# Moving the first late groups' column loads beside the last blocks, with own columns asked for four groups ahead and two more buffers for the last layer's finished columns

## The edit

- Last stage: the 34 early groups are spread over 128 blocks and not over 131, so none lies behind the last three. The columns of the first three late groups are asked for at the blocks 123, 125 and 129 (before: one beside a block, two behind all blocks), and the first two of them are activated behind blocks 129 and 130 (before: both behind block 130). The first late group's sum takes the area of the early groups (`fin_ps`), the next two the areas of the last two blocks in the order in which those come free.
- Layers 1 and 2: a group's own columns are asked for as soon as ScalarE has used the group one earlier in that buffer, four groups ahead of the loop instead of three.
- Last layer: finished columns go alternately to the two buffers of `agg` and to the two of `rows`, which that layer does not use otherwise, so ScalarE waits for the store of four groups ago and not of two.

```diff
--- before.py
+++ after.py
@@ -239,8 +239,18 @@
         def pen_in_of(layer, g):
             return pen_in[g % 2], 16 * ((layer - 1) * uses(g % 2, 2) + g // 2 + 1)
 
+
+        def agg_of(layer, g):
+            if layer == LAYERS - 1 and g % 4 >= 2:
+                return rows[:, g % 2, :, :].rearrange("p a d -> p (a d)").rearrange("p (k f) -> p k f", k=KD)
+            return agg[:, g % 2, :, :]
+
         def agg_out_of(layer, g):
-            return agg_out[g % 2], 16 * (layer * uses(g % 2, 2) + g // 2 + 1)
+            if layer < LAYERS - 1:
+                return agg_out[g % 2], 16 * (layer * uses(g % 2, 2) + g // 2 + 1)
+            if g % 4 >= 2:
+                return row_out[g % 2], 16 * ((LAYERS - 1) * uses(g % 2, 2) + g // 4 + 1)
+            return agg_out[g % 2], 16 * ((LAYERS - 1) * uses(g % 2, 2) + g // 4 + 1)
 
         def row_out_of(layer, g):
             return row_out[g % 2], 16 * (layer * uses(g % 2, 2) + g // 2 + 1)
@@ -341,7 +351,7 @@
 
                     def store_cols(g):
                         sp.wait_ge(agg_ready[layer], 2 * g + 2)
-                        sp.dma_start(agg_cols[layer][g, :, :], agg[:, g % 2, :, :].rearrange("p k f -> p (k f)")).then_inc(agg_out[g % 2], 16)
+                        sp.dma_start(agg_cols[layer][g, :, :], agg_of(layer, g).rearrange("p k f -> p (k f)")).then_inc(agg_out_of(layer, g)[0], 16)
 
                     if not one:
                         for g in range(FILLS):
@@ -353,9 +363,10 @@
                             load_pen(g)
                     for g in range(NG):
                         if not one:
-                            if g + FILLS < NG:
-                                sp.wait_ge(i_full[layer], g + 1)
-                                load_own(g + FILLS)
+                            for ahead in ([FILLS, FILLS + 1] if g == 0 else [g + FILLS + 1]):
+                                if ahead < NG:
+                                    sp.wait_ge(i_full[layer], ahead - FILLS + 1)
+                                    load_own(ahead)
                             if g + 2 < NG:
                                 sp.wait_ge(z_ready[layer], 2 * g + 2)
                                 load_pen(g + 2)
@@ -372,7 +383,7 @@
                     if layer == 0 and LAYERS > 2:
                         sp.wait_ge(w_t, 2)
                         load_weights(2)
-                    for g in (NG - 2, NG - 1):
+                    for g in range(NG - 2 if more else NG - 4, NG):
                         sp.wait_ge(*agg_out_of(layer, g))
 
                 sort()
@@ -513,18 +524,21 @@
                             act.wait_ge(sum_ready[layer], 2 * g + m + 1)
                             if m == 0:
 
-                                if g >= 2:
-                                    if more:
-                                        act.wait_ge(row_turned[layer], g - 1)
+                                if g >= 2 and more:
+                                    act.wait_ge(row_turned[layer], g - 1)
                                     act.wait_ge(*agg_out_of(layer, g - 2))
+                                elif g >= 4:
+                                    act.wait_ge(*agg_out_of(layer, g - 4))
+                                elif g >= 2:
+                                    act.wait_ge(*row_out_of(layer - 1, NG - 1 - (NG - 1 - g) % 2))
                                 elif not one:
                                     act.wait_ge(row_turned[layer - 1], NG)
 
                                     act.wait_ge(*agg_out_of(layer - 1, NG - 1 - (NG - 1 - g) % 2))
-                            nc.scalar.activation(agg[:, b, m, :], summ[:, b, m, :], ACT.Relu,
+                            nc.scalar.activation(agg_of(layer, g)[:, m, :], summ[:, b, m, :], ACT.Relu,
                                                  accum_out=sums[:, 0, m, g:g + 1]).then_inc(agg_ready[layer], 1)
                             act.wait_ge(agg_ready[layer], 2 * g + m + 1)
-                            nc.scalar.activation(sq[:], agg[:, b, m, :], ACT.Square, accum_out=sums[:, 1, m, g:g + 1]).then_inc(sq_ready[layer], 1)
+                            nc.scalar.activation(sq[:], agg_of(layer, g)[:, m, :], ACT.Square, accum_out=sums[:, 1, m, g:g + 1]).then_inc(sq_ready[layer], 1)
 
                     if not one:
                         act.wait_ge(bn_ready, layer)
@@ -973,10 +987,10 @@
             last_block = BLOCKS + (1 if REST else 0) - 1
             shapes = [(P, R)] * BLOCKS + ([(REST // RR, RR)] if REST else [])
 
-            after_block = [(g + 1) * (last_block + 1) // SLOTS - 1 for g in range(SLOTS)]
+            after_block = [(g + 1) * (last_block - 2) // SLOTS - 1 for g in range(SLOTS)]
             groups_after = [[g for g in range(SLOTS) if after_block[g] == n] for n in range(last_block + 1)]
 
-            loads_after, acts_after = [[[g for g in range(SLOTS + 1) if (after_block + [last_block + 2])[g] - ahead == n] for n in range(-ahead, last_block + 1)]
+            loads_after, acts_after = [[[g for g in range(SLOTS) if after_block[g] - ahead == n] for n in range(-ahead, last_block + 1)]
                                        for ahead in (5, 2)]
 
             late_groups = range(SLOTS, NG)
@@ -1009,7 +1023,8 @@
 
             def sum_of(g):
 
-                return [fin_ps, *(ps[:, 0:G, :] for ps in sum_ps)][(g - SLOTS + 1) % 3 if g >= SLOTS else 0]
+                areas = [fin_ps, sum_ps[1 - last_block % 2][:, 0:G, :], sum_ps[last_block % 2][:, 0:G, :]]
+                return areas[(g - SLOTS) % 3 if g >= SLOTS else 0]
 
             def rows_of(g):
                 if SLOTS <= g < SLOTS + NX:
@@ -1069,8 +1084,10 @@
                         else:
                             load_rows(SLOTS + n + NX - 3 - last_block)
                         load_groups(n)
-                    for g in (SLOTS + 1, SLOTS + 2):
-                        load_cols(g)
+
+                        for g, beside in ((SLOTS, last_block - 7), (SLOTS + 1, last_block - 5), (SLOTS + 2, last_block - 1)):
+                            if n == beside:
+                                load_cols(g)
                     for n in (last_block - 1, last_block):
                         credit(n)
                         load_rows(SLOTS + n + NX - 1 - last_block)
@@ -1120,11 +1137,11 @@
                     def add_group(g):
                         pe.wait_ge(slot_in[g % AHEAD], 16 * (g // AHEAD) + 16)
                         pe.wait_ge(act_ready, g + 1)
-                        if SLOTS <= g < SLOTS + 2:
-                            pe.wait_ge(y_b, PAIRS * (last_block + 1))
-                        if g >= SLOTS + 2:
+                        if SLOTS < g <= SLOTS + 2:
+                            pe.wait_ge(y_b, PAIRS * (last_block + g - SLOTS - 1))
+                        if g > SLOTS + 2:
                             pe.wait_ge(y_f, g - 2)
-                        elif 0 < g < SLOTS:
+                        elif 0 < g <= SLOTS:
                             pe.wait_ge(y_f, g)
                         for q in range(0, G, 2):
                             nc.tensor.matmul(sum_of(g)[:, q:q + 2, :].rearrange("p r d -> p (r d)"), ident[:],
@@ -1240,7 +1257,8 @@
                         for g in groups_after[n]:
                             of_group(g)
                         activate_ahead(n)
-                    activate(SLOTS + 1)
+                        if last_block - 2 < n:
+                            activate(SLOTS + n - last_block + 1)
                     for g in late_groups:
                         of_group(g)
                         if g + 2 < NG:
```

## The computation

```python
for l in range(3):
    xi = x[src]; xj = x[dst]
    e = relu((xj - xi) @ thetas[l].T + xi @ phis[l].T)
    agg = segment_max(e, src, num_segments=N)
    agg = where(agg < -1e30, 0.0, agg)
    mu = agg.mean(axis=0); var = agg.var(axis=0)
    x = relu((agg - mu) * rsqrt(var + 1e-5) * gammas[l] + betas[l])
out = layernorm(x_input + x)
```

## The kernel as it stood

| what | value |
|---|---|
| time, median of three | 2383.72 us (2382.07 to 2390.25) |
| the profiled execution's own time | 2384.03 us |
| its span | 2382.3 us |
| TensorE busy | 1928.9 us (81%), 8736 matmuls |
| VectorE busy | 1762.3 us (74%) |
| ScalarE busy | 1591.5 us (67%) |
| GpSimd busy | 1347.8 us (57%) |
| DMA traffic over the span | 599.88 MB, mean 252 GB/s |
| granted TensorE clock, mean | 0.939 |

### Its profile

How to read it: one execution, slowest core, us unless ns; L and a number is a source line. 1 busy time by engine, 2 the same in 40 slices (tenths; PEclk the granted TensorE clock), 3 DMA queues, 4 the chain that set the end, 5 groups by cost and what they waited for, 6 DMA issues and landing times. The chain is left out here.

```text
span 2382.3 us, 29881 instructions
## 1 busy us (share of the span) xinstructions
PE 1928.9 (81%) x8736; PEld 1371.8 (58%) x8770; DVE 1762.3 (74%) x4001; ACT 1591.5 (67%) x3327; POOL 1347.8 (57%) x1342
## 2 busy tenths in 40 slices
PE   4773787787785777887877999997899989999874
PEld 2442666666664666776665888885444444444443
DVE  8785666666665677777777999997777777777743
ACT  8970444444443565665665999996888888888864
POOL 9964777777777777777773655550221222112246
PEclk8885999999997899999998999998999999999998
DMA  1005677777774466665665777665999999999983
GB/s 31 1 1 213 226 240 253 260 248 248 256 257 162 156 211 193 201 204 192 213 194 197 233 233 236 229 229 202 409 417 414 412 409 416 405 410 403 406 323 130
DMA packets 206023, 599.88 MB, mean 252 GB/s; under 512 B 36420, under 2 KB 90195, under 8 KB 205478
## 3 DMA queue, kind: packets, MB, share of 16 engines
q1 hardware_dynamic: 152550, 472.25, 53.3%
q0 software_dynamic: 53312, 125.73, 16.3%
HBM read 316.53 MB, written 284.22 MB: 252 GB/s over the span
## 5 line engine op out<-in xcount | busy, mean ns | idle before, releaser
L426 POOL DMA_INDIRECT fresh<-agg_rows,gat_pos x392 | 404.7, 1032 | 219.1 <-issue 109.0
L630 PE MATMUL v_ps<-x_high,w_high 128*128 128x512 f32 x1176 | 481.6, 410 | 0.3 <-DVE x_low L893 0.3
L1095 POOL DMA_INDIRECT out_dram<-slot,put_src x168 | 165.7, 986 | 553.5 <-ACT slot L1213 256.9
L632 PE MATMUL v_ps<-x_high,w_low 128*128 128x512 f32 x1176 | 466.3, 397 | 0.0
L631 PE MATMUL v_ps<-x_low,w_high 128*128 128x512 f32 x1176 | 466.1, 396 | 0.0
L1116 PE MATMUL sum_ps<-xb,ident 128*128 128x512 f32 (+1 forms) x784 | 412.1, 607 | 64.8 <-ACT xb L1213 39.7
L913 DVE TENSOR_TENSOR_SCAN top<-mask,top,v_ps 128x512 f32<-128x512 bf16 x294 | 375.6, 1278 | 87.4 <-PE v_ps L632 76.1
L1213 ACT ACTIVATE xb<-sum_ps,shiftb,rstdb 128x256 f32<-128x256 f32 (+1 forms) x784 | 371.9, 569 | 60.1 <-DVE shiftb L1189 60.1
L500 ACT ACTIVATE x_full<-xt_ps,bn_b,bn_a 128x512 f32<-128x512 f32 x196 | 142.0, 775 | 233.7 <-PE xt_ps L611 233.7
L611 PE MATMUL xt_ps<-ident,fresh 128*128 128x128 f32 x1176 | 167.3, 289 | 145.1 <-DMA fresh<-agg_rows,gat_pos 132.9
L1175 DVE BATCH_NORM_STATS2 bstatsb<-sum_ps 128x6 f32<-128x256 f32 (+1 forms) x784 | 272.6, 417 | 5.7 <-PE sum_ps L1117 2.9
(11 more groups left out here) (198 smaller groups left out, 3256.7 us busy)
## 6 DMA issues: line engine op xcount, KB each, us to landing
xb<-in_x_dram SPq DMA_DIRECT2D x130, 768.0 KB, 10.2
out_dram<-xb SPq DMA_DIRECT2D x130, 768.0 KB, 10.7
agg_cols<-agg SPq DMA_DIRECT2D x147, 512.0 KB, 2.9
agg_rows<-rows SPq DMA_DIRECT2D x98, 512.0 KB, 4.4
own<-agg_cols SPq DMA_DIRECT2D x98, 512.0 KB, 5.5
own_rows<-own SPq DMA_DIRECT2D x49, 512.0 KB, 5.7
own_f<-agg_cols SPq DMA_DIRECT2D x49, 512.0 KB, 10.1
slot<-own_rows SPq DMA_DIRECT2D x42, 512.0 KB, 10.8
```

The source lines that it names most:

```text
L426: nc.gpsimd.indirect_dma_start(to[:, g % FILLS, j, :], None, from_[:, :], bass.IndirectOffsetOnAxis(ap=places[:, t:t + 1], axis=0)).then_i ...
L630: nc.tensor.matmul(to[:, :], w_high[:, s, k, out_m], x_high[:, b, s, k, :], start=(start and k == 0), stop=False)
L632: ins = nc.tensor.matmul(to[:, :], w_low[:, s, k, out_m], x_high[:, b, s, k, :], start=False, stop=((one and s == 1 or not one and s == 0) ...
L1095: nc.gpsimd.indirect_dma_start(out[:, :], bass.IndirectOffsetOnAxis(ap=put_src[:, t:t + 1], axis=0), rows_of(g)[:, j, :], None, bounds_che ...
```

## Measured

About level: a run takes 0.27% less time than it did.

| | before | after |
|---|---|---|
| median of 20 runs each, same chip | 2384.95 us | 2378.67 us |
| ratio after/before, 95% interval | | 0.9973 [0.9964, 0.9982] |
| the profiled execution's own time | 2384.03 us | 2378.24 us |
| its span | 2382.3 us | 2376.5 us |
| TensorE, VectorE busy | 1928.9, 1762.3 us | 1924.8, 1760.3 us |

What follows compares the result with a forecast made beforehand. TensorE was taken to bound the last layer, DMA the blocks and GpSimd the late groups. Layers 0, GpSimd's start 11 us earlier (2283, not 2293.9), less 2 us for a later wait: -9 us, 2374.7 us, range 2368 to 2381.

Steps and rivals of the forecast that it cites:

- the larger chance: Whole kernel: faster by over 0.3%, chance 0.63; within 0.3% had 0.33, slower by over 0.3% had 0.04.
- the handover: From the last block's end to GpSimd's start on the late groups: some 5 us, from ScalarE's 1.52, 0.65 and 1.93.
- the wait of 2 us: Late groups: the fourth's columns, asked for behind the last blocks' stores, should be waited for; 2 us taken off the gain.
- The layers are worth nothing: Last layer: earlier own columns and two more buffers remove waits TensorE hardly has; 0 us, within 2 us either way.
- The rival: Crowded DMA queues slow the last blocks and earlier column loads delay the middle layer's gathers: 2391 us; no chance of its own.
- The last blocks end later: Blocks, DMA full: columns and stored rows moved ahead cost 3.6 us at most, taken as 3 us.
- GpSimd sets the pace behind: Late groups: GpSimd is the limit, back to back at 5.17 us a group, 77.5 us for fifteen.

## Afterwards

### Why the prediction was nearly right

**Main cause.** The time fell by 6.3 us, 0.27% [0.18, 0.36], because GpSimd, which scatters the fifteen late groups behind the last block and is the limit of that part, gets its first late group sooner and then is never left waiting. The first late scatter starts 8.57 us behind the last block instead of 16.36, and the fifteen groups take 77.17 us instead of 80.01: 10.6 us together. Of that the longer blocks take back about 2 us. What is left, 8 to 9 us, is at the upper end of the interval of 4.3 to 8.6 us; in this pair of traces layers that were 3.0 us longer make up the difference, for a reason that stays open. With the last stage's part alone, the layers as before, the ratio was 0.9970 [0.9958, 0.9983], beside 0.9969 [0.9956, 0.9981] for the whole change on the same chip; with the layers' part alone, on another chip, it was 1.0000 [0.9985, 1.0015]. On that other chip the last stage's part alone gave only 0.9991 [0.9978, 1.0005], so its worth is known to some 0.15%, not better.

**The time and the chances.** Forecast were 2374.7 us in a range of 2368 to 2381, a saving of 9 us, with 0.63 on faster by over 0.3%. The median was 2378.67 us, inside the range. The saving of 0.27% lies just under the bound that the larger chance was put on, and its interval reaches over both sides of it. That the sum came this near is in part luck. Handover and scatters were to gain 12 us, 14 less 2 for a later wait, and gained 10.6 in the traces: the handover was taken 3.6 us too short, and the wait of 2 us did not come. The forecast also had the second gap of GpSimd before, 0.89 us, as none.

**The layers are worth nothing.** Right. TensorE was busy 302.35 of 320.00 us in the last layer before and 302.45 after, and the layer took 353.5 to 354.8 us in all nine traces, with two buffers or four. The rival, that earlier loads of columns delay the middle layer's gathers, fell: that layer was 3.4 us longer in the trace after, but with the layers' part alone it was 534.5 us against 534.3 before, and with kernels whose layers were untouched it was 534.6, 537.6 and 540.6 us. So its length differs among kernels with the same layers, and one pair of traces must not be read as an effect of the change. Whether it belongs to the single execution or to the compiled kernel is not shown: the two kernels that were traced twice repeated theirs within 0.5 us (537.7 and 537.2, 534.6 and 534.6).

**The last blocks end later.** Right in kind, forecast as 3 us. In the pair of traces the blocks grew by 1.8 us, 637.2 to 639.0. The six traces with the early groups spread over 128 blocks have 638.3 to 642.4 us, 640.6 on average; the three with 131 have 637.0 to 640.3, 638.2 on average. That is 2.4 us with a scatter of the same size, in a stage whose DMA share is 1.02 before and after. How it divides between the loads and the closer groups is not settled: with the closer groups alone it was 638.3, with the earlier loads alone 637.0, one trace each.

**GpSimd sets the pace behind.** Right. Four scatters of 0.99 us with 0.30 us between them are some 5.17 us a group, forecast as 77.5 us for fifteen; measured were 77.17. After the change ScalarE finishes the last group at 2357.91 us and GpSimd its last scatter at 2365.64; the work ahead of it is done in time. The Trainium skill, "DMA: Bandwidth & Descriptors", section "Issuing engine by pattern", puts indirect transfers on GpSimd; all scatters of this kernel are issued there, and no run here tried another engine.

**The handover was sized too small.** This is the step that failed. The forecast had the first late group's sum ready together with the last block, so that the scatter would start 5 us behind it, with ScalarE's work as the only term. It started 8.57 us behind: the sum was ready 2.9 us after the last block, the statistics took VectorE 2.1 us more, and ScalarE sat idle 3.71 us for them, a wait that the forecast had put at nothing. The group's columns were activated only behind block 129, at 2275.94 to 2277.48 us, and TensorE, long done with the blocks, stood idle for them and then ran at half clock. TensorE's timeline after the change:

```profile
2277.57 2.05 PE L1147 MATMUL fin_ps<-xb,ident 128*128 128x512 f32 x2 [4.01 <-issue]
2279.41 1.68 PE L1151 MATMUL fin_ps<-ident,own_f 128*128 128x128 f32 x8
2280.93 1.02 PE L1147 MATMUL fin_ps<-xb,ident 128*128 128x512 f32 x2
```

VectorE's:

```profile
2282.88 1.42 DVE L1192 BATCH_NORM_STATS2 bstatsf<-fin_ps 128x6 f32<-128x256 f32 x4 [4.93 <-PE fin_ps L1151]
```

The same pair of wide matmuls takes 2.05 us behind the wait and 1.02 us later: the clock had fallen from its level of 2.4 GHz to 1.2 (the granted clock is 0.50 on average from 2274 to 2278 us, 0.66 from 2278 to 2282 and 1.00 from 2300 to 2310). The Trainium skill, "TensorE: Matmul & The Clock Gate", section "What's actually happening", gives 1.2 GHz for an idle TensorE and 2.4 GHz for a busy one. The rows agree: 2.05 us a pair after 4.01 us of idling, 1.02 later on. Adding the group took 5.27 us in all, against 3.76 us at full clock in the trace of the next paragraph, so the clock is some 1.5 us of the 3.6 (an estimate from these rows), and the rest is the late activation with TensorE's and VectorE's work behind it.

With the first two activations one block earlier the first pair of matmuls took 1.13 us and the scatter started 3.54 us behind the last block. That is 5.0 us sooner: 1.4 us are the second group's activation, which then no longer lies behind the last block, and the other 3.6 are ScalarE's wait, which was gone. That shows that late activation and low clock together were the 3.6 us.

**A later wait for columns was expected, 2 us.** It did not come in the change: ScalarE waited 0.67 us for the fourth group's columns and GpSimd had no gap beyond the usual 0.30. The two errors belong together. As the first group came late, the columns of the next ones had time to land. Where the first group came 5.0 us sooner, ScalarE waited 2.75 and 2.56 us for the columns of the third and fourth, GpSimd had 6.4 us of gaps, and the time was the same within the uncertainty, 0.9965 [0.9951, 0.9978] against 0.9969. The loads that are asked for beside and behind the last blocks are the next limit, which stays hidden as long as the first group is late.

**Which half of the last stage's change did it.** In the traces both were needed. Before the change two paths held the first late group: ScalarE waited 6.95 us for the columns of the second one, and VectorE's statistics, behind a late activation and matmuls at half clock, came another 0.27 us later. Spreading the early groups over 128 blocks without asking for the columns earlier left ScalarE waiting 7.04 us. Asking earlier without the new spread left an early group behind the last block, for whose PSUM area TensorE idled 6.20 us. The stretch from the last block to the end of the scatters shrank from 96.4 us to 91.9 and 90.9, and to 86.9 and 90.5 in two traces with both and the layers as before (85.7 and 85.8 with the whole change). The 90.5 has late gaps of GpSimd behind matmuls at half clock; in the handover itself the order is plain: 13.30 and 13.92 us with one half, 9.26 and 9.46 with both. The times show nothing of the 4 to 5 us that each half gained in its trace: 1.0008 [0.9993, 1.0024] and 0.9999 [0.9985, 1.0014]; but on the same chip both halves together gave 0.9991 [0.9978, 1.0005], so they do not show that both are needed either. Where the 4 to 5 us went is open. The intervals leave room for most of them in the second; and the middle layer was 6.3 and 3.3 us longer in these two traces than in the kernel before, which would hide them if it belongs to these kernels and not to the single execution. Earlier loads and an earlier activation were not tried apart from each other.

### What to carry to other kernels

At a seam between two stages, follow the first unit of the new stage through every engine, in order of time, and look for the one whose input is made last: a load asked for early helps only as far as the activation behind it and the buffer ahead of it are early too. Price the matmuls behind a long wait (4 us or more here) at the half-clock rows of the trace, not at those of the steady state. And where runs scatter by more than the effect, cut each trace into stages: a stage that the change does not touch shows how much of the difference is none of its doing, best with each kernel traced more than once.

### What the runs showed of the hardware

The length of TensorE's idle time does not alone decide at which clock it goes on. In the kernel before, a pair of wide matmuls at full clock follows 2.95 us of idling:

```profile
2341.39 1.10 PE L1130 MATMUL fin_ps<-slot,ident 128*128 128x512 f32 x2 [2.95 <-issue]
```

In the second trace of the whole change such a pair takes nearly twice as long after 2.06 us:

```profile
2353.94 2.04 PE L1147 MATMUL sum_ps<-slot,ident 128*128 128x512 f32 x2 [2.06 <-issue]
```

In between both occur: after 2.76 us the change's trace goes on at full speed (1.10 us, at 2289.11), while in the second trace of the last stage's part alone 2.75 us are followed by 2.05 us. There the third late group came late and GpSimd lost 3.02 us, and 1.65 us once more; two executions of this one kernel had 77.61 and 81.08 us from the first late scatter to the last. The waits of 4.00 to 6.44 us behind the blocks in the nine traces were all followed by the lower clock.
